# Attention products of two key tiles in every second step, side work in the others

**Trace summary.** How to read it: one execution, slowest core, us unless ns; L and a number is a source line. 1 busy time by engine, 2 the same in 40 slices (tenths; PEclk the granted TensorE clock), 3 DMA queues, 4 the chain that set the end, 5 groups by cost and what they waited for, 6 DMA issues and landing times.

```text
span 355.4 us, 6062 instructions; the slowest of 8 cores (343.1 to 355.4 us)
## 1 busy us (share of the span) xinstructions
PE 332.2 (93%) x1996; PEld 202.4 (57%) x1996; DVE 282.2 (79%) x512; ACT 256.7 (72%) x401; POOL 154.1 (43%) x322
## 2 busy tenths in 40 slices
PE   0799989999999999999999999999999999899993
PEld 0666866566665666666555656555665544335451
DVE  2846698999889988889999899999999777476343
ACT  1243599888889888887887988899888856434482
POOL 3660502445444622337454354354434454264263
PEclk9999699999999999999999999999999999995597
DMA  6937743041046340700526135070301200000013
GB/s 168 309 114 177 179 90 90 2 98 44 11 92 148 88 100 11 177 16 12 128 59 156 37 70 115 13 179 17 89 18 28 67 13 17 0 0 3 0 44 135
DMA packets 14383, 27.63 MB, mean 78 GB/s; under 512 B 3920, under 2 KB 9104, under 8 KB 14352
## 3 DMA queue, kind: packets, MB, share of 16 engines
q1 hardware_dynamic: 13408, 26.73, 31.0%
q10 hardware_dynamic: 944, 0.52, 0.6%
HBM read 5.25 MB, written 1.57 MB: 19 GB/s over the span
## 4 chain that ended last, share of the span: by engine, by line
PE 81%; DVE 7%; ACT 5%; issue 3%; DMA 3%; POOL 0%; SPq 0%; DVEq 0%; POOLq 0%; ACTq 0%
PE ps L852 16%; PE ps L884 14%; PE ps L871 12%; PE ps L833 11%; PE ps L775 5%; PE ps L783 4%; PE ps L708 3%; ACT neg_s L627 3%; DMA y<-x 3%; PE ps L942 3%; DVE attn L1115 2%; PE ps L954 2%; DVE neg_s L1104 2%; PE ps L807 2%; PE ps L921 2%
## 5 line engine op out<-in xcount | busy, mean ns | idle before, releaser
L627 ACT ACTIVATE neg_s<-neg_s,neg_max 128x1024 f32<-128x1024 f32 x96 | 110.5, 1152 | 36.6 <-DVE neg_s L1104 36.0
L1104 DVE TENSOR_SCALAR_CACHE_REDUCE neg_s<-ps 128x1024 f32<-128x1024 f32 x96 | 116.7, 1219 | 17.9 <-PE ps L833 16.2
L1115 DVE CUSTOM_DVE_ANT_0 attn<-ps,attn 128x1024 f32<-128x1024 f32 x96 | 117.0, 1218 | 10.6 <-ACT attn L611 7.5
L611 ACT ACTIVATE attn<-ps 128x1024 f32<-128x1024 f32 x96 | 97.1, 1011 | 8.2 <-PE ps L852 7.7
L471 POOL TENSOR_TENSOR crec<-csum,minus_one 128x1 f32<-128x1 f32 x96 | 52.6, 548 | 98.4 <-DVE csum L1115 98.2
L871 PE MATMUL ps<-gb_st,ga_st 96*128 96x512 f32 x192 | 70.8, 450 | 1.7 <-DVE csum L1115 1.5
L852 PE MATMUL ps<-q_st,k_st 98*128 98x512 f32 x192 | 70.6, 449 | 0.7 <-ACT attn L611 0.6
L884 PE MATMUL ps<-attn,vc 128*32 128x256 f32 x768 | 61.1, 391 | 1.3 <-POOL vc L480 1.3
L833 PE MATMUL ps<-k_st,q_st 96*128 96x512 f32 x186 | 60.8, 408 | 0.2
L852 PEld LDWEIGHTS ps<-q_st,k_st 98*128 98x128 f32 x192 | 28.7, 188 | 40.0 <-issue 25.9
L833 PEld LDWEIGHTS ps<-k_st,q_st 96*128 96x128 f32 x186 | 34.8, 192 | 8.8 <-DVE neg_s L1104 1.3
(11 more groups left out here) (108 smaller groups left out, 341.6 us busy)
## 6 DMA issues: line engine op xcount, KB each, us to landing
q_st<-q_hi SPq DMA_DIRECT2D x24, 128.0 KB, 2.3
k_st<-k_hi SPq DMA_DIRECT2D x24, 128.0 KB, 2.4
ga_st<-g_hi SPq DMA_DIRECT2D x24, 128.0 KB, 2.3
gb_st<-g_hi SPq DMA_DIRECT2D x24, 128.0 KB, 2.4
y<-x SPq DMA_DIRECT2D x4, 384.0 KB, 8.4
q_st<-q_lo SPq DMA_DIRECT2D x12, 128.0 KB, 2.4
k_st<-k_lo SPq DMA_DIRECT2D x12, 128.0 KB, 2.4
ga_st<-g_lo SPq DMA_DIRECT2D x12, 128.0 KB, 2.3
```

The source lines that it names most:

```text
L611: act.activation(attn[:, j % RING, :], wide(st_bank(j)), ACT.Exp).then_inc(st_exp, 1)
L627: act.activation(neg_s[:, s % COPIES, :], neg_s[:, s % COPIES, :], ACT.Exp, bias=neg_max[:, s:s + 1], scale=-1.0, accum_out=row_sum[:, s:s ...
L1104: dve.tensor_scalar(neg_s[:, s % COPIES, :], wide(s_bank(s)), -1.0, 3.4e38, ALU.mult, ALU.min, accum_out=neg_max[:, s:s + 1]).then_inc(s_m ...
L1115: dve.tensor_tensor_reduce(a, wide(gg_bank(j)), a, 1.0, 1e-8, ALU.mult, ALU.add, csum[:, j:j + 1]).then_inc(a_ok, 1)
```

**Timings so far.**

| what | before |
|---|---|
| median of 3 runs | 357.57 us (357.24 to 358.0) |
| profiled execution, slowest core, first to last instruction | 355.4 us |
| spans of the 8 cores | 343.1 to 355.4 us |
| TensorE matmul, busy share of the span | 332.2 us, 93% |
| VectorE | 282.2 us, 79% |
| ScalarE | 256.7 us, 72% |
| GpSimd | 154.1 us, 43% |
| TensorE's share of the chain that ended last | 81% |

**Computes.**

```python
q, k, v = split(layernorm(x) @ W_qkv)              # 12 heads of 32 channels, 1024 tokens
attn = softmax(q @ k.T * scale)                    # per head, 1024 x 1024
gw   = softmax(q @ gp.T / softplus(t))             # per head, 1024 x 20
attn = attn * (gw @ gw.T)
attn = attn / (attn.sum(over queries) + 1e-8)      # one sum per key
x = x + (attn @ v) @ W_proj
x = x + mlp(layernorm(x))                          # Kronecker-factored weights
```

**Patch.** A step with odd j holds no AV product any more; a step with even j holds those of two tiles, j - 4 and j - 3, back to back. From step 18 on the side work of q, k, v and the projection stands in the even steps, where j is odd: a half of q or k (six matmuls) and of v (twelve) is done in two such steps. The single-step items (logit, g, lse) stay.

```diff
+AV_RUN = 2
...
+def every_other(first, steps, pieces=6):
+    return tuple(first + 2 * (i * steps // pieces) for i in range(pieces))
...
-    ("logit", 1, 1, (18,)), ("k", 1, 0, over(19, 3)), ("k", 1, 1, over(22, 3)), ("lse", 2, 0, (25,)),
-    ("v", 1, 0, over(26, 4)), ("g", 1, 0, (30,)), ("g", 1, 1, (32,)), ("lse", 3, 0, (33,)),
-    ("v", 1, 1, over(34, 4)), ("q", 2, 0, over(38, 3)), ("lse", 4, 0, (41,)),
...
-    ("v", 2, 0, over(58, 6)), ("g", 2, 0, (64,)), ("lse", 7, 0, (65,)), ("g", 2, 1, (66,)),
-    ("v", 2, 1, over(67, 6)), ("lse", 8, 0, (73,)),
-    ("proj", 0, 0, (74, 75)), ("proj", 0, 1, (76, 77)), ("proj", 0, 2, (78, 79)), ("lse", 9, 0, (81,)),
-    ("proj", 0, 3, (82, 83)), ("proj", 1, 4, over(84, 2, 4)), ("proj", 1, 5, over(86, 3, 4)), ("lse", 10, 0, (89,)),
-    ("proj", 1, 6, over(90, 3, 4)), ("proj", 1, 7, over(93, 3, 4)), ("lse", 11, 0, (97,)),
+    ("logit", 1, 1, (18,)), ("k", 1, 0, every_other(18, 2)), ("k", 1, 1, every_other(22, 2)), ("lse", 2, 0, (25,)),
+    ("v", 1, 0, every_other(26, 2)), ("g", 1, 0, (30,)), ("g", 1, 1, (32,)), ("lse", 3, 0, (33,)),
+    ("v", 1, 1, every_other(34, 2)), ("q", 2, 0, every_other(38, 2)), ("lse", 4, 0, (41,)),
...
+    ("v", 2, 0, every_other(58, 2)), ("g", 2, 0, (64,)), ("lse", 7, 0, (65,)), ("g", 2, 1, (66,)),
+    ("v", 2, 1, every_other(68, 2)), ("lse", 8, 0, (73,)),
+    ("proj", 0, 0, (74, 74)), ("proj", 0, 1, (76, 76)), ("proj", 0, 2, (78, 78)), ("proj", 0, 3, (80, 80)), ("lse", 9, 0, (81,)),
+    ("proj", 1, 4, (82, 82, 84, 84)), ("proj", 1, 5, (86, 86, 86, 88)), ("lse", 10, 0, (89,)),
+    ("proj", 1, 6, (90, 90, 90, 92)), ("proj", 1, 7, (92, 94, 94, 94)), ("lse", 11, 0, (97,)),
...
-                if 0 <= j - AV_LAG < TILES:
-                    weigh_values(j - AV_LAG)
+                if 0 <= j - AV_LAG < TILES and (j - AV_LAG) % AV_RUN == AV_RUN - 1:
+                    for i in range(AV_RUN):
+                        weigh_values(j - AV_LAG - AV_RUN + 1 + i)
                 if 0 <= j + 1 < TILES:
                     transposed(j + 1)
```

More of the change, by code:

```diff
@@ L75 @@
     ("lse", 0, 0, (8,)), ("q", 1, 0, over(8, 4)), ("q", 1, 1, over(12, 4)), ("logit", 1, 0, (16,)), ("lse", 1, 0, (17,)),
-    ("logit", 1, 1, (18,)), ("k", 1, 0, over(19, 3)), ("k", 1, 1, over(22, 3)), ("lse", 2, 0, (25,)),
-    ("v", 1, 0, over(26, 4)), ("g", 1, 0, (30,)), ("g", 1, 1, (32,)), ("lse", 3, 0, (33,)),
-    ("v", 1, 1, over(34, 4)), ("q", 2, 0, over(38, 3)), ("lse", 4, 0, (41,)),
-    ("q", 2, 1, over(42, 4)), ("k", 2, 0, over(46, 3)), ("lse", 5, 0, (49,)),
-    ("k", 2, 1, over(50, 4)), ("logit", 2, 0, (54,)), ("logit", 2, 1, (56,)), ("lse", 6, 0, (57,)),
-    ("v", 2, 0, over(58, 6)), ("g", 2, 0, (64,)), ("lse", 7, 0, (65,)), ("g", 2, 1, (66,)),
-    ("v", 2, 1, over(67, 6)), ("lse", 8, 0, (73,)),
-    ("proj", 0, 0, (74, 75)), ("proj", 0, 1, (76, 77)), ("proj", 0, 2, (78, 79)), ("lse", 9, 0, (81,)),
-    ("proj", 0, 3, (82, 83)), ("proj", 1, 4, over(84, 2, 4)), ("proj", 1, 5, over(86, 3, 4)), ("lse", 10, 0, (89,)),
-    ("proj", 1, 6, over(90, 3, 4)), ("proj", 1, 7, over(93, 3, 4)), ("lse", 11, 0, (97,)),
+    ("logit", 1, 1, (18,)), ("k", 1, 0, every_other(18, 2)), ("k", 1, 1, every_other(22, 2)), ("lse", 2, 0, (25,)),
+    ("v", 1, 0, every_other(26, 2)), ("g", 1, 0, (30,)), ("g", 1, 1, (32,)), ("lse", 3, 0, (33,)),
+    ("v", 1, 1, every_other(34, 2)), ("q", 2, 0, every_other(38, 2)), ("lse", 4, 0, (41,)),
+    ("q", 2, 1, every_other(42, 2)), ("k", 2, 0, every_other(46, 2)), ("lse", 5, 0, (49,)),
+    ("k", 2, 1, every_other(50, 2)), ("logit", 2, 0, (54,)), ("logit", 2, 1, (56,)), ("lse", 6, 0, (57,)),
+    ("v", 2, 0, every_other(58, 2)), ("g", 2, 0, (64,)), ("lse", 7, 0, (65,)), ("g", 2, 1, (66,)),
[3 more added lines that the diff above has]
+    ("proj", 1, 6, (90, 90, 90, 92)), ("proj", 1, 7, (92, 94, 94, 94)), ("lse", 11, 0, (97,)),
 ]
```

**Effect.** Slower: a run takes 3.9% more time than it did.

The change made the kernel slower: the ratio to the kernel before is 1.0392 (95% interval 1.0354 to 1.0429), about 14 us. The median of 4 runs is 374.86 us (370.15 to 377.87) against 357.4 us; two of the four were lengthened by a lower clock on some cores (375 us and more on the slowest), and the ratio leaves them out. The forecast was 362.5 us, range 353 to 368.

The account below looks back on a forecast made before the run. TensorE was taken as the bound, VectorE close behind. Heavy pairs cost 5 us, projection pairs 1.5 us, light pairs nothing, and the drain gives 1 us back: a loss of 5 us, near 362.5 us, range 353 to 368 us.

Parts of the forecast that it names:

- Two AV products back to back save 0.12 us a pair: In steps with two AV products, one way into and out of the narrow column groups falls away: about 5 us saved over 48 pairs.
- S waits 0.26 us for VectorE once a pair: In the step without AV and with side work at its end, TensorE waits some 0.26 us until VectorE frees the score bank.
- Heavy pairs: About 20 pairs of steps with heavy side work lose 0.26 + 0.1 - 0.12 = 0.24 us each, 5 us.
- projection pairs 0.15 us: Some ten pairs of steps with projection side work lose 0.15 us each, 1.5 us together.
- light pairs nothing: Pairs of steps with light side work were to cost nothing.
- the 0.1 us for merged blocks: Where two blocks of side work become one, overlap at their edges is lost, an estimated 0.1 us.
- The drain gives 1 us back: The drain was to gain 1 us, set against the losses of the pairs.

**Why the prediction had the right sign and too small a size.**

The forecast was a loss of 5 us; the time rose by about 14 us (ratio 1.0392). The main cause: the change leaves every second step with nothing between one ST and S and the next but GG, while the engines that empty their PSUM banks need longer than that. S to S took 1.96 us where the products last 1.71 us, and ST to ST 1.85 us or more. On one core at full clock 37 pairs of steps became 11.2 us longer, and two clashes over a PSUM bank added 6.5 us. With the clashes removed and the side work moved into that gap, ahead of both ST and S, the metric was as before (ratio 1.0026, interval 0.9978 to 1.0074); with the clashes alone removed the ratio was 1.0364. Part of that step is the clock: in the profiled executions four cores ran at half of it late in the kernel with the clashes alone removed, and none with the side work moved too. In the stretch from the GG of tile 8 to that of tile 94, at full clock in both, the move gave 7.5 us of 11.3 back; the other 3.8 us stay, most of them in the projection pairs.

- *Two AV products back to back save 0.12 us a pair.* Right in size: 1.00 us in place of 1.12 to 1.14. That it is the way into and out of the narrow column groups was not tested.
- *S waits 0.26 us for VectorE once a pair, as 0.68 + 1.22 us and the signal, some 1.97 us, stand against 1.71 us.* Right in the mechanism and, for this interval, in size: 1.96 us. It was not the only wait there. ScalarE's exp of ST holds the next ST for nearly as long, and the two run side by side, so the price of a pair is the longer of the two. With the side work put between ST and S alone, S no longer waited for VectorE, and the time stayed where it was (ratio 1.0405): ST's wait for ScalarE grew from 7.7 to 12.0 us.
- *Heavy pairs (side work of q, k or v) cost 0.24 us each, projection pairs 0.15 us, light pairs nothing: 5 us with the drain's gain.* This is the first step that failed, in its sizes: the sum of the pairs was 6.3 us, and 37 pairs together cost 11.2 us. In the pairs of steps 39 to 52 with q and k, as heavy as the prediction meant, the price was 0.27 us, near the forecast, but not by its terms: with the side work gathered alone these pairs took 5.66 us against 5.68 before, so the 0.1 us for merged blocks was not there. That leaves about 0.39 us of waiting a pair in place of 0.26 (an estimate: 0.27 and the 0.12 saved). The projection pairs cost 0.30 us each, twice the 0.15, and with the AV pairs alone, the side work left where it was, already 0.25. Pairs called light were not free: steps 65 and 66, with only the small log-sum item and a transpose, went from 5.36 to 5.82 us, and to 5.83 with the AV pairs alone. The term of nothing had no reason, and a wait of S for VectorE was there without heavy side work too. v of the last group, spread over six steps before and put into two now, cost up to 0.77 us a pair; with the side work gathered alone one of its pairs already cost as much (5.24 to 6.06 us).
- *The drain gives 1 us back.* It gave nothing: a pair of steps took 3.43 us before and 3.51 after, and GG now waits 0.18 us a pair for ScalarE there.
- *What the prediction did not see at all, the second step that failed:* the sum has no term for banks shared between items. The new table puts two users of the one side bank into the same step, twice. In step 18 TensorE waited 2.1 us for VectorE and then worked for a while at the lower clock, which made that pair 4.4 us longer; in step 92 it waited 1.5 us for ScalarE, and that pair grew by 2.1 us. With the two items moved the pairs took 5.80 and 5.45 us in place of 10.23 and 7.05. The diff shows both: an item's last step and the next item's first step in the same bank are equal, while the bank is emptied one step later.
- On one core the losses add up to 17.4 us; the metric shows 14 us because three cores of the kernel before run at half the clock late in it and so already set a longer time. One run of that kernel, with no core under a mean clock of 0.979, took 352.07 us, and against that the changed kernel's fastest run (370.15 us) is 18 us longer, so the clock brought the outcome nearer to the forecast. What lowers it there was not settled.

The low clock behind the bank wait agrees with the Trainium skill, "TensorE: Matmul & The Clock Gate", Part 1: the gate has two levels and follows how busy TensorE has just been. Here TensorE was busy 0.91 of 3.00 us, and the six matmuls behind that took 2.92 us in place of 1.46. "Perfetto Trace Analysis" of the Trainium skill, section Optimization Strategy, says that the same gap repeating on the engine that should be saturated can mean that there is not enough SBUF or PSUM for the next tile. The trace agrees: a gap of 0.2 to 0.4 us ahead of ST in most heavy pairs, at products that have one pair of banks and no second. More banks were not tried.

**What to carry to other kernels.**

When work is gathered from two steps into one to save switches on an engine, look at the step that is left thin: each single-buffered product in it has a loop of its own through the engine that empties the bank, and the shortest distance between two uses must stay above the longest of these loops, not only the mean. Check all such loops together, since removing the longest only shows the next, and put the filler where it lies inside all of them. In a table of steps, check each pair of neighbours in a bank for the step in which the bank is emptied, not only for the order.

**What the runs showed of the hardware.**

TensorE's clock can fall late in the kernel although TensorE is busy: from 300 to 320 us one core of the kernel before had TensorE busy 18.72 of 20 us at the full clock, then waited 0.65 us for VectorE, and from 320 to 340 us it was granted 0.57. The 19.35 us of busy time there are at half the clock for the most part, where each product takes longer. Five of the eight cores kept the full clock there, though they waited 0.7 us at the same line. The cores that lost it have spans of 353.7 to 355.4 us, the others 343.1 to 350.0. In the profiled executions such a late stretch was there on some or all cores with the side work alone moved, with the bank waits alone removed and with the side work ahead of S, and on no core of the changed kernel, of the AV pairs alone and of the side work ahead of both ST and S. So two kernels with the same time can differ by 4 us in a stretch at full clock. What decides it was not settled.
